# Top-two experts in gathered tiles, with most expert weights cast to bfloat16 ahead of their use

### What does this kernel compute?

```python
# x: (4, 2048, 2048); W_in: (6144, 2048); expert_w: (8, 2048, 2048)
x = x + attn(layernorm(x))       # Q, K, V = split(X W_in^T + b); rope on half of the features
                                 # A = sum_s K/|K| * V;  Y = (A * Q) W_out^T + b;  Y + X
x = x + ffn(layernorm(x))

def ffn(x, gate_w, expert_w, expert_b):          # 8 experts, top 2
    logits = einsum('td,ed->te', xf, gate_w)
    top_w, top_i = top_k(logits, 2); top_w = softmax(top_w)
    gates = zeros((T, 8)).at[arange(T)[:, None], top_i].set(top_w)
    y = einsum('td,edo->eto', xf, expert_w) + expert_b[:, None, :]
    return einsum('te,eto->to', gates, y)
```

### What was edited?

Each token is sent to its top two experts alone. The tokens of an expert are gathered into tiles of 128 rows; 23 tiles hold them however they are spread (16 full ones and up to 7 for remainders), and all 23 are always computed, for each of four slices of 512 output columns. While O runs, VectorE ranks each token among those of its expert. Then a plan is computed on the chip: the order of the experts, the tiles, the row lists, and for each tile which weight buffer it reads. The normalised rows go to DRAM (`xsc`) and come back by indirect DMA, tile by tile, and are transposed again. Each of the 16 matmuls of a group takes the address of its weights from a register. The results go to DRAM (`ysc`); for each token the two rows are gathered, weighed and added to `x1`, which is kept in DRAM (`x1s`) as well. The bias matmuls move to the combine. Between the weight loads of the projections, GpSimd issues 24 DMAs that cast the weights of three of the four slices from float32 to bfloat16, DRAM to DRAM; the fourth slice is cast when it is loaded, as before. Six weight buffers take the place of four.

```diff
-NWE = 4
+NWE = 6
+NS = 4
+NT = 23
+NPRE = 3
+NEED = [0, 1, 2, 3, 4, 5, 6, 8]                      # tile at which a slice's piece is needed
+REL = [NT * (j + 1) // 8 for j in range(8)]          # tiles after which its buffer is free
...
+        self.e_wb = [nc.dram_tensor(f"e_wb{s}", [NE * 128, ND * 512], BF16).ap() for s in range(NPRE)]
...
# TensorE
+        def turn(i):
+            te.wait_ge(self.d_xg[i % 2], 16 * (i // 2 + 1))
+            for b in range(2):
...
+                for k in range(8):
+                    dc = b * 8 + k
+                    tr = te.transpose(self.ps_tr(b)[:, k * 128:(k + 1) * 128],
+                                      self.xg[i % 2][:, dc * 128:(dc + 1) * 128], sm["ident"][:, :])
+                tr.then_inc(S("trg"), 1)
+        def expert(s, i):
+            G = e_group(s, i)
             ps = self.ps[G % NB]
+            if i in NEED:
+                n = 8 * s + NEED.index(i)
+                te.wait_ge(self.d_we[n % NWE], 16 * (n // NWE + 1))
+            if s == 0:
+                te.wait_ge(S("x2g"), 2 * i + 2)
+            regs = [te.alloc_register(f"off_{s}_{i}_{dc}") for dc in range(ND)]
+            te.reg_load(regs, sm["tb"][0:1, s % 3, i, :])
             self.bank_free(te, G)
+            for dc in range(ND):
+                off = te.snap(regs[dc], min_val=0, max_val=64 * 1024 - 512, donate=True)
+                mm = te.matmul(ps[:, :], self.x2g[i][:, dc, :], self.wall[:, bass.ds(off, 512)],
+                               start=(dc == 0), stop=(dc == ND - 1))
+                addr = te.lower_val(off * 2 + self.base)
...
+            mm.then_inc(S("mm"), 1)
+        turn(0)
+        turn(1)
+        te.wait_ge(S("tb"), 1)
+        for s in range(NS):
+            for i in range(NT):
+                expert(s, i)
+                if s == 0 and i + 2 < NT:
+                    turn(i + 2)
...
# ScalarE: results of a tile, PSUM to SBUF to DRAM, two buffers
+        for n in range(NS * NT):
+            G = G_E + n
+            s.wait_ge(S("mm"), G + 1)
+            if n >= 2:
+                s.wait_ge(self.d_ye[n % 2], 16 * (n // 2))
+            s.activation(out=self.ye[n % 2][:, :], in_=self.ps[G % NB][:, :],
+                         func=AF.Copy).then_inc(S("yev"), 1)
+            store(n)
+            if n + 2 < NT:
+                place_rows(n + 2)
...
# GpSimd: casts ahead, one after each of 18 projection weights, then three more, three during O
+        def ahead(n):
+            s, e = n // NE, n % NE
+            g.dma_start(out=self.e_wb[s][e * 128:(e + 1) * 128, :],
+                        in_=self.e_w[s][e * 128:(e + 1) * 128, :]).then_inc(self.d_pre[s], 16)
...
+            if 14 <= seq < 32:
+                ahead(seq - 14)
+            elif seq in (35, 39, 43):
+                ahead(18 + (seq - 35) // 4)
...
+        def weights(n):
+            s, j = n // 8, n % 8
...
+                p = n - NWE
+                g.wait_ge(S("mm"), e_group(p // 8, REL[p % 8] - 1) + 1)
...
+            if j == 0 and s < NPRE:
+                g.wait_ge(self.d_pre[s], 16 * NE)
+            g.indirect_dma_start(out=self.we[n % NWE], out_offset=None,
+                                 in_=(self.e_wb[s] if s < NPRE else self.e_w[s])[:, :],
+                                 in_offset=bass.IndirectOffsetOnAxis(ap=sm["widx"][:, j:j + 1], axis=0)
+                                 ).then_inc(self.d_we[n % NWE], 16)
+        def rows_in(i):
...
+            g.indirect_dma_start(out=self.xg[i % 2][:, :], out_offset=None, in_=self.xsc[:, :],
+                                 in_offset=bass.IndirectOffsetOnAxis(ap=sm["gidx"][:, i:i + 1], axis=0)
+                                 ).then_inc(self.d_xg[i % 2], 16)
+        def results_in(n):
+            s, t = n // NTO, n % NTO
...
+            for j, to in enumerate((self.cy1[k], self.cy2[k])):
+                g.indirect_dma_start(out=to[:, :], out_offset=None, in_=self.ysc[s][:, :],
+                                     in_offset=bass.IndirectOffsetOnAxis(ap=sm["pos"][:, t, j:j + 1], axis=0)
+                                     ).then_inc(self.d_cy[k], 16)
...
```

More of the change, by code:

```diff
@@ L29, with e_group @@
 NPB = 8
-NWE = 4
-KORD = [0, 4, 1, 5, 2, 6, 3, 7, 8, 9, 10, 11, 12, 13, 14, 15]
[L36 to L46, removed]
+NWE = 6
[4 more added lines that the diff above has]
+REL = [NT * (j + 1) // 8 for j in range(8)]
+KORD = [0, 4, 1, 5, 2, 6, 3, 7, 8, 9, 10, 11, 12, 13, 14, 15]
 G_K, G_V, G_Q, G_O, G_E = 0, 64, 128, 160, 192
-EEND = {}
-for _i, _g in enumerate(EG):
-    EEND[_g[1]] = G_E + _i + 1
 def k_group(o_pos, c):
     return c * 8 + o_pos if o_pos < 8 else 32 + (o_pos - 8) * 4 + c
+def e_group(s, i):
+    return G_E + s * NT + i
 class Program:
@@ L114, in declare @@
+        self.xr = [sb(f"xr{i}", [128, D], F32, B + (152 + 8 * i) * K) for i in range(2)]
+        self.x2T = [sb(f"x2T{i}", [128, ND, 128], BF16, B + (168 + 4 * i) * K) for i in range(2)]
         self.bo = sb("bo", [128, D], F32, B + 176 * K)
[L115 to L119, removed]
-        self.small = {}
@@ L121, in declare @@
-        for name, shape, dt in [
-            ("ident", [128, 128], BF16), ("iota_f", [128, 128], BF16), ("iota_p", [128, 1], F32),
+        self.xln2 = [sb(f"xln2_{i}", [128, D], BF16, B + (184 + 4 * i) * K) for i in range(3)]
+        self.blk = sb("blk", [128, NTO, 2, 64], BF16, B + 16 * K)
+        self.row = sb("row", [128, NTO, 2, 256], BF16, B + 18 * K)
+        self.wall = sb("wall", [128, 64 * K], BF16, B)
+        self.woff = [16 * K * i + (32 * K if i >= 2 else 0) for i in range(NWE)]
@@ new lines, in declare @@
+        self.we = [self.wall[:, self.woff[i] // 2:self.woff[i] // 2 + ND * 512] for i in range(NWE)]
+        self.x2g = [sb(f"x2g{i}", [128, ND, 128], BF16, B + ((128 + 4 * i) if i < 15 else (32 + 4 * (i - 15))) * K)
+                    for i in range(NT)]
+        self.ye = [sb(f"ye{i}", [128, 512], F32, B + (188 + 2 * i) * K) for i in range(2)]
+        self.xg = [sb("xg0", [128, D], BF16, B + 192 * K), sb("xg1", [128, D], BF16, B + 60 * K)]
+        offs = [192] + [32 + 6 * i for i in range(3)] + [128 + 6 * i for i in range(5)]
@@ new lines, in declare, with place @@
+        self.cy1 = [sb(f"cy1_{i}", [128, 512], F32, B + o * K) for i, o in enumerate(offs)]
+        self.cy2 = [sb(f"cy2_{i}", [128, 512], F32, B + (o + 2) * K) for i, o in enumerate(offs)]
+        self.cx1 = [sb(f"cx1_{i}", [128, 512], F32, B + (o + 4) * K) for i, o in enumerate(offs)]
+        self.gT = sb("gT", [NE, NTO, 128], BF16, B + 198 * K)
+        self.eb = sb("eb", [NE, 512], BF16, B + 200 * K)
+        self.small = {}
+        def place(o, items):
+            for name, shape, dt in items:
+                n = int(np.prod(shape[1:])) * {BF16: 2, U16: 2, F32: 4, U32: 4}[dt]
+                self.small[name] = sb(name, shape, dt, o)
+                o += (n + 31) // 32 * 32
+            return o
@@ L152, in declare @@
         self.d_xr = [sem(f"d_xr{i}") for i in range(2)]
+        self.d_x1 = [sem(f"d_x1_{i}") for i in range(3)]
+        self.d_x2 = [sem(f"d_x2_{i}") for i in range(3)]
+        self.d_xg = [sem(f"d_xg{i}") for i in range(2)]
+        self.d_ye = [sem(f"d_ye{i}") for i in range(2)]
+        self.d_pre = [sem(f"d_pre{s}") for s in range(NS)]
+        self.d_cy = [sem(f"d_cy{i}") for i in range(9)]
+        self.d_cx = [sem(f"d_cx{i}") for i in range(9)]
         self.d_bc = sem("d_bc")
@@ L318, in pe @@
[L318 to L332, removed]
+            t = i // 4 - 1
@@ new lines, in pe @@
+            if t >= 0 and i % 4 == 1:
+                transpose2(t)
+            if t >= 0 and i % 4 == 2:
+                logits(t)
+            if t >= 0 and i % 4 == 3:
+                ranks(t)
+        transpose2(7)
+        logits(7)
+        ranks(7)
+        te.matmul(self.ptr[1][:, 0:NE], sm["ones_b"][:, :], sm["msum"][:, NTO, :],
+                  start=True, stop=True).then_inc(S("cnt"), 1)
+        for n in range(2 * NTO):
+            te.wait_ge(S("hot"), n // 2 + 1)
+            mm = te.matmul(self.ptr[0][0:64, 0:256], self.blk[:, n // 2, n % 2, :], self.row[:, n // 2, n % 2, :],
+                           start=(n == 0), stop=(n == 2 * NTO - 1))
@@ new lines, in pe @@
+        mm.then_inc(S("seg"), 1)
+        te.wait_ge(S("segc"), 1)
+        te.wait_ge(S("sel"), 1)
+        for k in range(2):
+            mm = te.matmul(self.psm[:, 64:64 + NT], sm["seg"][:, k * 128:(k + 1) * 128], sm["sel"][:, :],
+                           start=(k == 0), stop=(k == 1))
+        mm.then_inc(S("gi"), 1)
+        def turn(i):
+            te.wait_ge(self.d_xg[i % 2], 16 * (i // 2 + 1))
+            for b in range(2):
+                n = 2 * i + b
+                if n >= 2:
+                    te.wait_ge(S("x2g"), n - 1)
+                else:
+                    te.wait_ge(S("gidx"), 1)
+                for k in range(8):
+                    dc = b * 8 + k
+                    tr = te.transpose(self.ps_tr(b)[:, k * 128:(k + 1) * 128],
```

(198 more changed lines are left out.)

339 lines of the change are left out of this document (227 added, 112 removed).

### What does the profiler show before the change?

The page is one execution under the profiler, slowest core; times in us unless marked ns, Lnnn a source line. Parts: engine busy times, 40 slices in busy tenths (PEclk is TensorE's granted clock), DMA queues, the critical chain, the costliest instruction groups (busy, mean ns, idle before and its releaser), DMA issues.

```text
span 1676.6 us, 18860 instructions; the slowest of 8 cores (1671.4 to 1676.6 us)
## 1 busy us (share of the span) xinstructions
PE 1603.5 (96%) x7728; PEld 732.9 (44%) x7728; DVE 533.3 (32%) x932; ACT 216.6 (13%) x223; POOL 46.4 (3%) x93
## 2 busy tenths in 40 slices
PE   1599999999999999998999999999999999999999
PEld 1244444444444444454444444444444444444444
DVE  2355233374444402544223332222222222222222
ACT  2466144300000122432000000000000000000000
POOL 1000100000000000000000000000000000000000
PEclk9999999999999999999999999999999999999999
DMA  9632622333553504229343424343425252525422
GB/s 203 200 125 102 101 38 38 89 57 70 88 88 63 102 1 151 77 46 156 72 80 63 88 51 86 65 90 62 95 56 100 51 101 50 101 50 101 101 76 76
DMA packets 22435, 142.85 MB, mean 85 GB/s; under 512 B 2760, under 2 KB 2760, under 8 KB 14544
## 3 DMA queue, kind: packets, MB, share of 16 engines
q0 software_dynamic: 12272, 100.73, 33.4%
q1 hardware_dynamic: 10080, 40.92, 7.0%
HBM read 233.99 MB, written 8.39 MB: 145 GB/s over the span
## 4 chain that ended last, share of the span: by engine, by line
PE 94%; DMA 3%; ACT 1%; DVE 1%; issue 1%; DVEq 0%; SPq 0%; ACTq 0%
PE ps L314 52%; PE ps L210 33%; PE ps L258 7%; DMA bcol<-b_col 1%; DMA xs<-x_all 1%; PE ps L306 1%; PE ptr L197 1%; ACT xlnT L356 0%; PE ptr L270 0%; DVE acc L530 0%; ACT xln L343 0%; DVE bn L599 0%; PE ptr L238 0%; PE psm L282 0%; ACT x2T L458 0%
## 5 line engine op out<-in xcount | busy, mean ns | idle before, releaser
L314 PE MATMUL ps<-we,x2T 128*128 128x512 bf16 x4096 | 893.3, 380 | 5.6 <-DVE x L677 5.6
L314 PEld LDWEIGHTS ps<-we,x2T 128*128 128x128 bf16 x4096 | 398.4, 98 | 489.8 <-issue 16.9
L210 PE MATMUL ps<-xlnT,wr 128*128 128x512 bf16 x2560 | 561.2, 382 | 18.1 <-ACT xlnT L356 18.1
L677 DVE SCALAR_TENSOR_TENSOR x<-ps,gate,x 128x512 f32<-128x512 f32 x256 | 192.0, 751 | 667.7 <-PE ps L314 667.6
L210 PEld LDWEIGHTS ps<-xlnT,wr 128*128 128x128 bf16 x2560 | 251.3, 98 | 323.2 <-issue 28.3
L258 PE MATMUL ps<-wo,yT 128*128 128x512 bf16 x512 | 111.6, 379 | 1.2 <-ACT yT L426 1.2
L538 DVE SCALAR_TENSOR_TENSOR pb<-ps,bcol,kT 128x512 bf16<-128x512 f32 x64 | 48.0, 751 | 110.9 <-PE ps L210 110.9
L258 PEld LDWEIGHTS ps<-wo,yT 128*128 128x128 bf16 x512 | 49.6, 98 | 60.4 <-issue 1.7
L197 PE MATMUL ptr<-ident,xln 128*128 128x128 bf16 x256 | 20.1, 241 | 42.3 <-ACT xln L343 42.3
L364 ACT ACTIVATE kT<-ps,bcol 128x512 bf16<-128x512 f32 x64 | 43.9, 686 | 128.2 <-PE ps L210 128.2
L530 DVE TENSOR_TENSOR acc<-acc,sq 128x2048 f32<-128x2048 f32 x15 | 34.4, 2293 | 66.3 <-ACT sq L394 65.7
(11 more groups left out here) (76 smaller groups left out, 297.2 us busy)
## 6 DMA issues: line engine op xcount, KB each, us to landing
we<-e_w POOLq DMA_DIRECT2D x32, 2048.0 KB, 14.8
xs<-x_all SPq DMA_DIRECT2D x16, 1024.0 KB, 5.5
wr<-w_k POOLq DMA_DIRECT2D x16, 512.0 KB, 20.7
wr<-w_v POOLq DMA_DIRECT2D x16, 512.0 KB, 5.1
wo<-w_o POOLq DMA_DIRECT2D x4, 2048.0 KB, 19.3
wr<-w_q POOLq DMA_DIRECT2D x16, 512.0 KB, 6.1
xr<-x_all SPq DMA_DIRECT2D x8, 1024.0 KB, 5.1
y<-x SPq DMA_DIRECT2D x32, 256.0 KB, 2.5
```

What stands on the lines that cost most here:

```text
L210: mm = te.matmul(ps[:, :], self.wr[seq % NR][:, dc, :], xh[:, dc, lo:lo + CH], start=(dc == 0), stop=(dc == ND - 1))
L314: mm = te.matmul(ps[:, :], self.x2T[:, dc, t * 128:(t + 1) * 128], self.we[si % NWE][:, dc, :], start=(dc == 0), stop=(dc == ND - 1))
L677: v.scalar_tensor_tensor(out=self.x1[t][:, q * 512:(q + 1) * 512], in0=self.ps[G % NB][:, :], scalar=1.0 if kind == "B" else sm["gate"][:, ...
```

### What were the times without the change?

| what | us |
|---|---|
| median of 3 runs | 1,677.42 (1,676.25 to 1,823.4) |
| profiled execution, and its span on the slowest core | 1,678.14; 1,676.6 |
| TensorE matmuls busy | 1,603.5 (96%) |
| first and last start of an expert matmul | 762.4; 1,672.5 |
| VectorE busy | 533.3 (32%) |
| ScalarE busy | 216.6 (13%) |

### Did it help?

The kernel now needs 7.2% more time.

The changed kernel takes 1,798.17 us (median of 4 runs, 1,793.7 to 1,828.14); against the kernel before the ratio is 1.072 (95% interval 1.0663 to 1.0777). It is slower, by about 120 us, where a gain of over 400 us was forecast. (Runs in which one die was disturbed are left out of the ratio.) The profiled execution took 1,793.75 us, its span 1,792.2 us.

A forecast was written before the change was run, and what follows sets the result against it. It took TensorE to bound the old expert stage and DMA the new one; 762 us until the experts plus 15, 35, 450 and 10 gave about 1,270 us, likeliest 1,240 us, range 1,150 to 1,330 us.

The forecast's parts named there:

- TensorE's work in the experts, 350 us: Expert stage: 1,472 matmuls at 218 ns, 321 us, plus 368 transposes at 79 ns, 29 us, in place of 893 us.
- the strongest way to no gain: Expert matmuls: computing address registers costs TensorE's sequencer 300 ns each, adding 440 us, about 1,680 us; chance of slower 0.03.
- 270 us of casts, hidden but for 15 us: Attention: 24 casts ahead add 270 us of DMA; ten weight buffers hide most, 15 us of stalls allowed.
- The price of 11 us a cast: Casts ahead, during attention: each of the 24, 2 MB written, takes about 11 us of DMA.
- The experts bound by DMA at 450 us: Expert stage: DMA and not TensorE bounds it, at about 450 us with imperfect overlap.
- 435 us forecast: Expert stage's DMA: 93 us for weights still cast, 144 us for bfloat16 weights, 198 us for rows, results and output.
- Routing in front of the experts, 35 us: Before the experts: ranks, plan, gather and first weights are now exposed, some 35 us.
- The tail, 10 us: After the experts: the last combine and stores add about 10 us.

### Why was the prediction wrong?

The main cause of the measured outcome: ahead of each of the 92 expert tiles, TensorE's sequencer loads 16 registers with the addresses of the weights, at 4.08 us a tile (375 us in all). With constant addresses and neither such loads nor the register operations (so that a tile meets the weights of a fixed place in the order and not of its own expert), and all else kept, the kernel took 1,595.45 us in place of 1,793.75 us and was faster than the one before (1,676.69 us). That is 200 us, all of it in the stage of the experts (573 us in place of 774). The casts in DRAM are the second cause: they hold up the attention by 167 us and save 75 us in the experts; without them alone the kernel took 1,703.14 us, still slower than before. Without both it took 1,567.2 us.

- **TensorE's work in the experts, 350 us: wrong.** The count of matmuls was right, but they were priced at 218 ns each with nothing between the tiles. The prediction saw that addresses come from registers and named it as the strongest way to no gain, with 0.05 for all ways to none; but it put that risk on steps of 300 ns for each matmul, 440 us in all. The trace shows 36 ns for each of the two operations per matmul, and a tile of 16 matmuls takes 3.63 us with them at the upper clock and 3.62 us without; what was not hidden was the load of the registers ahead of each tile, which the sum put at nothing. Of its 375 us, 284 us show as idle TensorE without a named releaser. Taking the loads away shortened the stage by 202 us: TensorE was idle for 130 us less, as waits for DMA came out from behind the loads, and busy for 72 us less with the same matmuls (459.6 and 387.6 us). These 72 us came with the clock: after a stop of some 4.5 us a tile's matmuls were at times 0.43 us apart (1.2 GHz) and not 0.22 (2.4 GHz). The mean granted clock of the stage does not show this, 0.84 with the loads and 0.83 without, since it counts the idle time as well; the busy time of the experts' matmuls does, 429.3 us with the loads and 354.3 us without. Loading one register and computing the 16 addresses from it brought the time to 1,654.53 us, so most of the cost is the load of sixteen and not the indirect address as such.
- **270 us of casts, hidden but for 15 us: wrong in size and in its consequence.** The price of 11 us a cast is that of a cast from DRAM into SBUF (62.70 MB in 36.7% of 900 us, in the experts of the kernel before). The casts from DRAM to DRAM took more: in V and Q the DMA engines were busy for 0.95 x 486 = 462 us where they had been for 0.37 x 354 = 131 us, and moved 36.9 MB more (124 GB/s over 486 us, less 66 GB/s over 354 us), which is 17.6 casts of 2.1 MB, 18.8 us each. That is 24 x 18.8 = 451 us and not 270, in an attention that already used 0.37 of the engines. The ten weight buffers did not hide it: the weights of V and Q landed 126.1 and 121.8 us after their issue (median; 5.1 and 6.1 before), TensorE waited 107 us for them, and V and Q went from 354 to 486 us. Put into the kernel before with nothing else of the change, the casts made it 152 us slower. The Trainium skill's page "DMA: Bandwidth & Descriptors", section "SWDGE vs HWDGE vs iDMA", says that a cast during DMA has to be issued from GpSimd. The trace agrees as far as it goes: all 24 casts, all weights and the gathers are issued by GpSimd and together make up the 179.91 MB of the one software queue. Tables of the same 512 KB that SyncE loaded through another queue between 290 and 720 us landed after 31.6 and 48.4 us, far earlier than the weights. That the weights waited behind the casts issued before them fits this, but the order in the queue was not varied.
- **The experts bound by DMA at 450 us: hidden by the loads, and too short.** In the changed kernel DMA was busy for only 0.52 of the stage, so it did not bound it. With the loads gone it was busy for 0.75 x 573 = 430 us, against 435 us forecast: the sum of the DMA work was about right. What failed is the overlap, for which the prediction allowed 15 us: the stage took 573 us, and TensorE, whose program has the tiles in a fixed order, waited in it 65 us for gathered rows, 63 us for weights, 34 us for the bias and 25 us for the combine. That the few buffers (two for gathered rows, one for the combine of three of the four slices) make the transfers wait for one another is likely but was not tried, nor which of these waits would have to go first.
- **Routing in front of the experts, 35 us: right** (from 945 us, when the last token tile's transposes begin, to 980 us). **The tail, 10 us: wrong**; it took 37 us after the last expert matmul, the last slice's eight combines behind their gathers.

The forecast was 762 us until the experts, 15 of stalls, 35 of routing, 450 of experts and 10 of tail, shaded from 1,272 to 1,240 us; measured are 762 + 183 + 35 + 775 + 37 = 1,792 us. Of the 183 us until the end of O, which the prediction put at 15, the casts account for 174: without them the last token tile's transposes begin at 772 us and not at 945. The first expert tile then starts at 813 us, 51 us after that of the kernel before, and 42 of those are the routing.

### What carries over to other kernels?

Where a change makes addresses dynamic, price the instructions that bring them into registers, on the sequencer of the engine that is to run without a gap: here 253 ns for each further register, ahead of every 3.5 us of matmuls. Load few registers and compute little, or arrange the data so that the address is constant and the indirection lies in the DMA that fills the buffer (this last was not built here). Work moved to an earlier stage "off the critical path" has to be priced in that stage's slack with the measured duration of the same kind of transfer (here DRAM to DRAM, not DRAM to SBUF) and against what else needs the DMA engines and the same queue then; weigh what it takes there against what it saves later.

### What did the runs show of the hardware?

- A load of registers on TensorE's sequencer takes 287 ns for one register and 4,077 ns for sixteen, and matmuls behind it wait (284 us of idle TensorE for 92 loads of sixteen). The Trainium skill's page "DMA: Bandwidth & Descriptors", section "Latency and other measured facts", gives a floor of about 600 ns for a `tensor_load`; here one register, loaded from SBUF, took less than half of that, and the measurement decides.
- Two register operations of 36 ns per matmul were hidden (a tile of 16 in 3.63 us at the upper clock, 3.62 us without them); with three, a tile took 5.2 us. What limits there beyond the added operation was not isolated.
- A cast of 2 MB (written) from DRAM to DRAM took 18.8 us of all DMA engines, against 11 us from DRAM into SBUF (both worked out above); what makes it dearer was not isolated. Between 845 and 895 us, with casts under way, another queue suffered too: a 1 MB read on SyncE's queue landed 50.9 us after its issue, where the median over the span was 8.2 us, and O stood still for 36 us behind such a read. In all, TensorE waited 44.3 us for normalised rows in and behind O; without the casts it waited 8.6 us, and with the casts put into the kernel before, which stores no rows there, 10.9 us.
